# Stores of x and loads of inverse degrees issued by ScalarE instead of SyncE in a graph network

## What was changed

In layer 0 SyncE stores the new x as before, and in layers 0 and 1 it loads the inverse degrees as before. For x made in layers 1 and 2 the two store transfers of each tile are now issued by ScalarE, at the same place in `order` and after the same waits; so are the loads of inverse degrees for the tiles of layers 2 and 3. `inverse_in` is the function as it was (L1124 to L1138). It moves 100 stores (two for each of 50 tiles) and 50 loads.

```diff
+def x_store(e, c, m, s, l, i):
+
+    t, to = c.done[i][1], (l + 1) % 2
+    e.wait_ge(s["lo"], i + 1)
+    if l:
+        e.wait_ge(s["chunk"], c.NCH * l)
+    for p, n in ROWS:
+        e.dma_start(m.XD[to][TN * t + p:TN * t + n, :].rearrange("p (a d) -> p a d", a=2),
+                    m.xps[to][p:n, :, D * t:D * t + D]).then_inc(s[f"xd{to}"], 16)
 def sync_program(e, a, c, m, s):
...
-        elif what == "inv":
+        elif what == "inv" and l < 2:
             inverse_in(e, c, m, s, l, i)
...
-        elif what == "xstore":
-            t, to = c.done[i][1], (l + 1) % 2
-            e.wait_ge(s["lo"], i + 1)
-            if l:
-                e.wait_ge(s["chunk"], c.NCH * l)
-            for p, n in ROWS:
-                e.dma_start(m.XD[to][TN * t + p:TN * t + n, :].rearrange("p (a d) -> p a d", a=2),
-                            m.xps[to][p:n, :, D * t:D * t + D]).then_inc(s[f"xd{to}"], 16)
+        elif what == "xstore" and l == 0:
+            x_store(e, c, m, s, l, i)
...
# in scalar_program, whose other steps stay:
+        elif what == "xstore" and l:
+            x_store(e, c, m, s, l, i)
+        elif what == "inv" and l >= 2:
+            inverse_in(e, c, m, s, l, i)
```

## What the kernel has to compute

```python
def _rgcn_layer(X, W, root, bias, gamma, beta, src, dst, etype, inv_deg):
    h = jnp.einsum('ni,rio->rno', X, W)
    msg = h[etype, src] * inv_deg[:, None]
    agg = jax.ops.segment_sum(msg, dst, num_segments=X.shape[0])
    out = agg + X @ root + bias
    mu = jnp.mean(out, axis=-1, keepdims=True)
    var = jnp.mean(jnp.square(out - mu), axis=-1, keepdims=True)
    out = (out - mu) * jax.lax.rsqrt(var + EPS) * gamma + beta
    return jax.nn.elu(out) + X
...
cnt = cnt.at[dst, edge_type].add(1.0)
inv_deg = 1.0 / jnp.maximum(cnt[dst, edge_type], 1.0)
for l in range(4):
    X = _rgcn_layer(X, weights[l], roots[l], biases[l], ln_gamma[l], ln_beta[l], src, dst, edge_type, inv_deg)
...
x = x + _L0_gnn_ref(_layernorm(x, axis=-1), ...)
x = x + _L0_ffn_ref(_layernorm(x, axis=-1)[None], ...)[0]   # top-2 of 8 experts
```

## The kernel as it stood

| what | value |
|---|---|
| time, median of 3 runs | 2576.96 us (2575.09 to 2579.57) |
| the profiled execution's own time, and its span | 2578.01 us, 2576.2 us |
| TensorE products, busy | 2104.3 us (82%) |
| VectorE, busy | 1563.4 us (61%) |
| GpSimd, busy | 1257.0 us (49%) |
| ScalarE, busy | 823.9 us (32%) |
| packets of SyncE's queue (q1) | 273.04 MB, 34.4% of 16 engines' span |
| packets of ScalarE's queue (q10) | 11.08 MB, 1.7% of 16 engines' span |

### One profiled run, no edit

One profiled execution on the slowest core, in us unless ns is written; L12 is line 12 of the kernel. 1 busy time (PEld: TensorE's weight loads), 2 busy tenths in 40 slices (PEclk: granted clock), 3 DMA queues, 4 the chain that ended last, 5 costly groups with the idle time before them and its releaser, 6 DMA issues. The chain is left out here.

```text
span 2576.2 us, 46242 instructions
## 1 busy us (share of the span) xinstructions
PE 2104.3 (82%) x16341; PEld 1303.9 (51%) x16341; DVE 1563.4 (61%) x4433; ACT 823.9 (32%) x1679; POOL 1257.0 (49%) x1223
## 2 busy tenths in 40 slices
PE   2587888888889888998889888898897888774993
PEld 1344555455554455555545555554454554454992
DVE  7966666565675366565635655565364656565665
ACT  3655555354464111111111211111010111123992
POOL 2065443444400466666526666662656656652441
PEclk6689899899999999999989999999998989886996
DMA  5346555565544586666548777665775655532335
GB/s 120 80 133 180 156 171 163 166 177 172 165 124 152 177 260 220 209 216 194 172 143 251 228 233 225 216 211 162 220 225 167 181 161 161 172 98 64 93 97 178
DMA packets 211689, 443.95 MB, mean 172 GB/s; under 512 B 40881, under 2 KB 137150, under 8 KB 209795
## 3 DMA queue, kind: packets, MB, share of 16 engines
q1 hardware_dynamic: 138291, 273.04, 34.4%
q0 software_dynamic: 61408, 156.79, 20.9%
q10 hardware_dynamic: 11760, 11.08, 1.7%
HBM read 336.54 MB, written 103.89 MB: 171 GB/s over the span
## 5 line engine op out<-in xcount | busy, mean ns | idle before, releaser
L1447 POOL DMA_INDIRECT n_BIG<-n_xd,n_SIDX x1080 | 1115.1, 1032 | 1090.8 <-PE n_PS L1932 466.5
L1913 PE MATMUL n_PS<-n_BIG 125*128 125x500 f16 x4800 | 1193.7, 388 | 60.7 <-issue 38.2
L1913 PEld LDWEIGHTS n_PS<-n_BIG 125*128 125x128 f16 x4800 | 441.4, 100 | 500.7 <-issue 131.0
L1932 PEld LDWEIGHTS n_PS<-n_OW,n_BIG 128*128 128x128 f16 x4320 | 254.6, 99 | 210.0 <-issue 81.3
L1932 PE MATMUL n_PS<-n_OW,n_BIG 128*128 128x84 f16 (+21 forms) x4320 | 304.5, 202 | 59.3 <-issue 51.0
L1952 PE MATMUL n_PS<-n_BIG,n_tabs 128*128 128x256 f16 x2400 | 312.1, 286 | 33.0 <-issue 31.6
L1627 DVE TENSOR_TENSOR n_ST<-n_PS,n_INVB 128x500 f32<-128x500 f32 x200 | 200.0, 1042 | 151.8 <-issue 52.8
L1952 PEld LDWEIGHTS n_PS<-n_BIG,n_tabs 128*128 128x128 f16 x2400 | 245.5, 103 | 84.2 <-issue 45.2
L1653 DVE SCALAR_TENSOR_TENSOR n_U<-n_PS,n_cw,n_BI 125x256 f32<-125x256 f32 x100 | 48.3, 483 | 366.0 <-remote 190.6
L1338 ACT ACTIVATE n_tabs<-n_ST 128x1000 f16<-128x1000 f32 x100 | 103.8, 1038 | 367.4 <-DVE n_ST L1627 236.4
L1322 ACT ACTIVATE n_BIG<-n_PS 128x500 f16<-128x500 f32 x300 | 163.4, 577 | 181.0 <-PE n_PS L1884 100.8
(11 more groups left out here) (276 smaller groups left out, 2259.9 us busy)
## 6 DMA issues: line engine op xcount, KB each, us to landing
n_BIG<-n_a SPq DMA_DIRECT2D x175, 625.0 KB
n_a<-n_BIG SPq DMA_DIRECT2D x12, 3125.0 KB
n_xg<-n_tabs SPq DMA_DIRECT2D x53, 481.9 KB
n_INVB<-n_ind SPq DMA_DIRECT2D x100, 250.0 KB
n_BIG<-n_xd,n_SIDX POOLq DMA_INDIRECT x1080
n_BIG<-in_L_ffn_W_dram SPq DMA_DIRECT2D x32, 512.0 KB
n_xd<-n_BIG SPq DMA_DIRECT2D x75, 112.0 KB
n_whl<-n_BIG SPq DMA_DIRECT2D x16, 512.0 KB
```

Of the source, the lines that this page charges most:

```text
L1447: e.indirect_dma_start(m.GR[:, g % GS, :], None, m.XD[l % 2][:, :], bass.IndirectOffsetOnAxis(ap=m.SIDX[:, i:i + 1], axis=0)).then_inc(s[f ...
L1913: ins = e.matmul(m.bank(2 * p + h, 0, W), m.xps[l % 2][0:TN, part, D * k + 128 * h:D * k + 128 * h + 128], m.RA[0:TN, c.slot_of(n), W * (k ...
L1932: ins = e.matmul(m.bank(2 * p + h, at, c.width[q]), m.GR[:, g % GS, D * part + 128 * h:D * part + 128 * h + 128], ow, start=(first == 0 an ...
```

## A guess before measuring

TensorE's own order was taken to bound the kernel from layer 1 on. SyncE's relief (0, perhaps 5 us gained) and boundary losses (0 to 3 us) summed to about -2 to +3 us: 2577 us, range 2563 to 2591 us.

## Timing with the edit

Slower: a run takes 1.9% more time than it did.

Over 8 runs each the changed kernel took 2628.78 us (2615.14 to 2632.12) against 2578.48 us (2571.01 to 2580.57): a ratio of 1.0186, 95% interval 1.0162 to 1.0209. The profiled execution took 2630.03 us, its span is 2628.3 us. The two later sets of experiments ran on two chips, where the kernel before took 2551.18 us and 2574.0 us, so they are told by their ratio to it.

The account below looks back on a forecast made before the run.

Parts of the forecast that it names:

- TensorE, in its own order of steps, bounds the kernel: From layer 1 on, TensorE's own order sets the time: busy in 82% of the span, with few waits.
- SyncE's freedom: Blockages of 64.2 and 132.5 us leave SyncE's queue, so adjacency loads go out earlier: 0 us, perhaps 5 us gained.
- the issuing of the 150 transfers: Mid-layer, 100 stores and 50 loads take 92 us of ScalarE, busy only 32%, and fit into its idle time.
- a tile comes about every 20 us: In the middle of a layer, tiles are about 20 us apart: 75 tiles in the last three layers, some 1500 us.
- up to 3 us are lost at the layer boundaries: At two boundaries the last tile's high-half copy may stand behind two stores, 1.5 us later: 0 to 3 us in all.
- The way to slower: ScalarE, held by waits for VectorE, delays following tiles' exponentials and copies; a third of 92 us reaches TensorE: 2607 us, chance 0.26.

## Afterwards

### Why the prediction was wrong

Forecast was no measurable change, 2577 us within 2563 to 2591; measured were 2628.78 us, 1.9% more. The main cause is shown: the loads of inverse degrees brought their semaphore wait into ScalarE's list, ahead of steps that TensorE needs sooner. With only the waits added to the kernel before, and every transfer still on SyncE, it took 1.0121 times its time (1.0080 to 1.0163). With all 150 transfers on ScalarE, but each load behind a step that waits for the same eviction anyway, it took 1.0012 times (0.9988 to 1.0036).

- **That TensorE, in its own order of steps, bounds the kernel: right.** Its products were busy 2104.3 us before and 2107.6 us after; of the added 52.1 us of span, 48.8 us are its idle time.
- **That SyncE's freedom is worth about 0 us: right, though less was freed than said.** With all 150 transfers on ScalarE, where no wait held up other steps, the kernel took 1.0012 times as long, and with the stores alone 0.9999 times. The adjacency loads are paced by slots that TensorE frees: with all 150 moved and nothing lost, SyncE's waits for TensorE there still rose from 325.2 to 477.8 us. The prediction took 132.5 us of waiting before the loads and 64.2 us before the stores out of SyncE's queue, but some of it belongs to transfers of earlier layers, which stay: 38.3 and 23.7 us were left. The Trainium skill, page "DMA: Bandwidth & Descriptors", section "Issuing engines are not separate DMA queues", says that transfers issued by different engines share the same 16 DMA engines and that a second issuer saves only the time of issuing. The ratios 0.9999 and 1.0012 agree, as no gain is seen.
- **That the issuing of the 150 transfers, estimated at 92 us of ScalarE, fits into its idle time in the middle of a layer: right for issuing, wrong for what came with it.** In the trace it came to 98.5 us, and where no wait stood in the way the kernel took 1.0012 times as long as before, within the noise. The failed step is the price put on the moved loads: 0.33 us each, set against an engine that is busy 32% of the span. Each load also carries a wait. SyncE's waiting before the loads, 3.4 us on average in the kernel before (132.5 us, 39 times), was counted as a blockage taken out. For the moved loads, which in that kernel start at 1268.4 us, it came to 98.6 us up to 2200 us (29 times), and it was moved to an engine on whose steps TensorE depends.
- **That a tile comes about every 20 us: true on average, but not where it mattered.** Two tiles can finish close together. In one place of layer 2 VectorE's evictions of two tiles (its products of the sums in PSUM with the inverse degrees) started 7.3 us apart before (1374.44 and 1381.70 us), and the copy of the first tile's turned x had to be made between them. Behind the load's wait it came only after the second: TensorE then idled 5.31 us, before 0.47 us. Over the whole trace TensorE's waits for that copy rose from 6.8 us (5 times) to 41.0 us (10 times), and those for the router's copy of x in layer 3, another step that came to stand behind the loads, from 10.7 to 24.5 us. Together that is 48.0 us, the size of the added idle time in this pair of traces. A load stands in the list of steps where a tile's products end; in 16 of the 50 places the copy of the tile before it is still to come behind it.
- **That up to 3 us are lost at the layer boundaries: held.** TensorE's three waits there came to 21.6 us, before 21.3 us.
- **The way to slower was named, with a chance of 0.26 and 2607 us:** ScalarE, held in order by waits for VectorE, delays the following steps. That is the mechanism. It was priced by a third of the issue time, when its size lies in the waits, which the trace of the kernel before already gave: some 100 us of them before the moved loads, while the kernel became 50.3 us slower (2628.78 - 2578.48).

In that place of layer 2 ScalarE stood idle 5.57 us until the eviction was done, then issued the load, then copied. The Trainium skill, page "DMA: Bandwidth & Descriptors", section "Anatomy of one DMA — SWDGE (gpsimd) path", says that DMA engines do not wait on semaphores, since the wait happens on the issuing sequencer before dispatch. The trace agrees.

What stays open: the parts don't add up. Loads alone cost 1.1%, stores alone nothing, both together 1.9 and 2.2% in two comparisons. Stores with waits, but the loads on SyncE, cost 1.5%; the remaining 0.7% come with moving the loads themselves, and why isn't shown. In the same place the copy began 0.46 us after the eviction's end where ScalarE issued the load, and 0.03 us after it with the wait alone. For 50 loads this would be some 21 us (an estimate), the size of what is missing (2634.12 - 2613.55 = 20.6 us), but such a copy stands behind only 16 of them, which would make 7 us. And without the stores, loads and waits measured the same (1.0106 and 1.0121). Nor do the waits seen in single traces size the loss: with the loads alone TensorE waited 51.0 us for the copy of the turned x, more than in the changed kernel, at about half of its loss.

### What to carry to other kernels

A transfer moved to another engine's queue takes its wait along. The time that the old queue waited at that line says how much waiting moves with it (here some 100 us, and the kernel lost 50.3 us). Look at which steps stand behind it in the new engine's list and how soon the bottleneck needs them; a low busy share says nothing about that. If it must move, put it behind a step that already waits for the same event: here that took the loss from 1.9 or 2.2% to 0.1%, within the noise.

### What the hardware showed unexpectedly

Issuing can take far longer than its median. On ScalarE two stores of one tile, 1.5 us as a rule, took 6.54 us. They began while SyncE was issuing two adjacency loads for 5.69 us, but another two stores begun in that stretch took the usual 1.53 us:

```profile
1427.07 5.69 SPq L1196 DMA_DIRECT2D n_BIG<-n_a  x2
...
1429.68 1.53 ACTq L1158 DMA_DIRECT2D n_xd<-n_BIG  x2
...
1431.39 6.54 ACTq L1158 DMA_DIRECT2D n_xd<-n_BIG  x2
...
1437.98 0.64 ACTq L1138 DMA_DIRECT2D n_INVB<-n_ind  x1
1438.72 0.59 ACT L1334 ACTIVATE n_XT<-n_PS 128x500 f16<-128x500 f16 x1 [6.37 <-issue]
```

In the kernel before, two stores took 6.56 us at 947.31 us on SyncE, which has no compute steps to hold up. On ScalarE the copy stood behind the stores and the next load, and TensorE idled 5.76 us. It was the only one of the kind in that trace. A second trace of the changed kernel has none (its longest single store took 1.73 us to issue), and that kernel was 2.2% slower than the one before, so it isn't the main cause; why it is long is open.
